# Causal attention of a fused two-layer model: three-product scores stacked in one float32r matmul, division after the value product, mask added by the matrix engine

## The chip, the cores and the metric

The kernel runs on one NeuronCore of one Trainium2 chip. The metric is the device time of one execution in microseconds (us). The engines are PE (TensorE: matmuls and transposes, results into PSUM banks of 128 partitions x 512 floats), DVE (VectorE), ACT (ScalarE), POOL (GpSimd) and SP, which issues the DMAs here. Every engine works through its own instruction list in order and waits for others by semaphores.

## The reference

The model has two layers. Layer 0 is a state-space block and a top-2 mixture of experts; layer 1 is causal attention and a top-4 mixture of experts. Only the attention of layer 1 is changed. Its input is a layer norm of x with per-batch shift and scale; x has 4 batches of 256 tokens and 256 features, and there are 16 heads of 16 features:

```python
q, k, v = (hn @ W for W in (Wq, Wk, Wv))     # 16 heads of 16; q and k turned by the rotary table
s = q @ k.T * 16 ** -0.5                     # per batch and head, 256 x 256
s = where(key > query, -inf, s)
x = x + gate * ((softmax(s) @ v) @ Wo)
```

All is float32. PE runs a float32r matmul as one record of the profile and a float32 matmul as two. Where the kernel uses float32r it splits a value a into a_hi (a as float32r) and a_lo = a - a_hi and adds the products hi*hi, hi*lo and lo*hi (the helper `mm3`, lines 190 to 194).

## The kernel before, in words

The program is a row of blocks, and all engines meet at the end of each. The block of the attention (lines 1424 to 1746) has its code by engine. Tokens are handled in 8 tiles of 128 (two per batch). What it does, in order:

- Lead: loads of the four weights, their transposes (L1445, L1452) and splits, the residual of layer 0, the layer norm and its transposes (L180) and splits.
- QKV: for each tile 18 `mm3` matmuls on PE (L1467 transposes q and k of the tile before, eight transposes); DVE applies the rotary table in four instructions (L1668, L1671 twice, L1677); ACT copies v (L1598) and the turned q and k (L1593). The 16 heads are laid out with 32 partitions a head, of which 16 hold data.
- Core: twelve units, three per batch: (first 128 queries, all 16 heads, 128 keys) and twice (last 128 queries, 8 heads, 256 keys). A unit has four banks r = 0 to 3 of 512 scores per query. Its steps are
  - scores (PE, L1499), float32 matmuls over 16 rows;
  - mask (DVE adds the triangle into PSUM, L1697), maximum (DVE, L1702), its multiple with -1/4 (DVE, L1706);
  - exponential with row sums (ACT, L1612, an instruction per head, each with a second record that reads the sum), reciprocal of the sums (DVE, L1687), product (POOL, L1574);
  - transposes of the probabilities (PE, L1516), copies to SBUF, two by ACT (L1631) and two by DVE (L1739);
  - values (PE, L1534), 32 output partitions per head; after a tile's last unit, the split (ACT L1621, DVE L1716), the projection with Wo as twelve `mm3` matmuls, and the residual (DVE L1724, L1727, L128).

The order is written by hand. PE's list is `scores(u + 1)`, then the transposes of unit u, which wait for POOL's products of u, then the projection of a finished tile, then the values of u. Scores of unit u + 1 need the banks that the exponentials of u read, so there is one set of four score banks.

Of the kernel before, what the change touches and what calls it, by code (L numbers as in the profile page):

```python
# [61 lines left out]
def build(nc, A, out):  # L62
    with ExitStack() as ctx:
# [30 lines left out]
        arena = sb("arena", [P, ARENA])  # L94
        halves = sb("halves", [P, HALVES], F32R)

# [1275 lines left out]
        take = carver()  # L1372
        w_raw = take(4, 2, D)
        prob_sb = take(4, 512)
        takeh = carver(halves, HALVES)
        w_t = takeh(3, 2, KD, D)
        w_o = takeh(2, 4, D)
        att_t = takeh(2, 4, P)
        wo_pad = take(2, AH, 32)
        qkp = take(2, 2, AH, 32)  # L1380
        r_a, r_b = (prob_sb[:, i].rearrange("p (h d) -> p h d", d=DH) for i in range(2))
        q_t = take(4, NT * P)
        k_t = take(4, NT * P)
        v_sb = take(NT, AH, 32)

        prob_t = w_raw.rearrange("p a b c -> p a (b c)")
        mx = take(4, 4)
        nmx = take(4, 4)
        rs = take(NT, AH)
        rrs = take(NT, AH)  # L1390
        otmp = take(D)

        W1 = 3 * D
        late = carver()
        late(ARENA - (E1 + 1) * W1)
        w1_raw = late(E1 + 1, 3, D)
        EARLY = 14
        assert take(1).offset % ARENA <= ARENA - (E1 + 1 - EARLY) * W1

        def load_experts(eng, e0, e1):  # L1400
            e = slice(e0, e1)
            eng.dma_start(w1_raw[:, e, 0, :], A["L1_ffn_expert_gate_w"][e].rearrange("e f h -> f e h")).then_inc(ld_w1, 16)
            eng.dma_start(w1_raw[:, e, 1, :], A["L1_ffn_expert_up_w"][e].rearrange("e f h -> f e h")).then_inc(ld_w1, 16)
            for e_ in range(e0, e1):
                eng.dma_start(w1_raw[:, e_, 2, :].rearrange("p (o f) -> p o f", o=2),
                              A["L1_ffn_expert_down_w"][e_].rearrange("(o p) f -> p o f", p=P)).then_inc(ld_w1, 16)

        names = ("ld_w dve_res pe_wt act_wt pe_qkv "
                 "act_v dve_ra dve_qk pe_qk act_qk pe_s dve_mask dve_mx dve_nm act_p pe_pt ev_pt_a "
                 "ev_pt_d pe_pv dve_rr pool_n act_at pe_wo dve_o dve_x dve_wt dve_at").split()  # L1410
        g_ = {n: sem("a_" + n) for n in names}
        (ld_wq, dve_res1, pe_wt, act_wt, pe_qkv, act_v, dve_ra, dve_qk, pe_qk, act_qk, pe_s, dve_mask, dve_mx, dve_nm, act_p, pe_pt,
         act_pt, dve_pt, pe_pv, dve_rr, pool_n, act_at, pe_wo, dve_o, dve_x, dve_wt, dve_at) = (g_[n] for n in names)
        ld_w1 = sem("ld_w1")

        wo_bank = (bank[7], bank[3])

        def tile_done(u):

            return 2 * units[u][0] + units[u][1] if u >= 0 and units[u][2][-1] == 3 else None  # L1420

        units = [(b, qt, js) for b in range(B) for qt, js in ((0, (0, 1, 2, 3)), (1, (0, 1)), (1, (2, 3)))]

        with nc.Block() as block:
            @block.sync
            def _(sp):
                for i_, nm in enumerate(("L1_attn_Wq", "L1_attn_Wk", "L1_attn_Wv", "L1_attn_Wo")):
                    sp.dma_start(w_raw[:, i_], A[nm].rearrange("(o p) d -> p o d", p=P)).then_inc(ld_wq, 16)
                sp.dma_start(w1_raw[:, E1, 0, :], A["L1_ffn_shared_gate_w"]).then_inc(ld_w1, 16)
                sp.dma_start(w1_raw[:, E1, 1, :], A["L1_ffn_shared_up_w"]).then_inc(ld_w1, 16)  # L1430
                sp.dma_start(w1_raw[:, E1, 2, :].rearrange("p (o f) -> p o f", o=2),
                             A["L1_ffn_shared_down_w"].rearrange("(o p) f -> p o f", p=P)).then_inc(ld_w1, 16)
                load_experts(sp, EARLY, E1)
# [6 lines left out]
            def _(pe):  # L1440
                pe.wait_ge(ld_wq, 64)
                for i_ in range(3):
# [5 lines left out]
                pe.wait_ge(pool_res, 2 * NT + 2)  # L1448
                for jj in range(2):
                    for j in range(2):  # L1450
                        for o in range(2):
                            last = nc.tensor.transpose(wo_bank[jj][:, (2 * j + o) * P:(2 * j + o + 1) * P],  # L1452
                                                       wo_pad[:, o, 4 * (2 * jj + j):4 * (2 * jj + j + 1), :]
                                                       .rearrange("p a b -> p (a b)"), ident)
                    last.then_inc(pe_wt, 1)
                norm_pe(pe, 2, bank[0:2])
                pe.wait_ge(dve_wt, 3)
                pe.wait_ge(norm_hT, 3 * NT // 2)

                def qk_transposes(t):  # L1460
                    pe.wait_ge(dve_qk, t + 1)
                    for s_ in range(2):
                        u = 2 * t + s_
                        if u >= 2:
                            pe.wait_ge(act_qk, u - 1)
                        for j in range(4):
                            last = nc.tensor.transpose(bank[4 + s_][:, j * P:(j + 1) * P],  # L1467
                                                       qkp[:, t % 2, s_, 4 * j:4 * j + 4, :].rearrange("p a b -> p (a b)"),
                                                       ident)
                        last.then_inc(pe_qk, 1)  # L1470

                for t in range(NT):
                    if t == 1:
                        pe.wait_ge(dve_wt, 5)
                    if t >= 2:
                        pe.wait_ge(dve_ra, 3 * (t - 1))
# [6 lines left out]
                    last.then_inc(pe_qkv, 1)  # L1483
                    if t:
                        qk_transposes(t - 1)
                qk_transposes(NT - 1)

                def scores(u):
                    b, qt, js = units[u]
                    nk = P * (qt + 1)  # L1490
                    if u == 0:
                        pe.wait_ge(act_qk, 2 * NT)
                        pe.wait_ge(dve_ra, 3 * NT)
# [11 lines left out]
                def values(u, t_done):  # L1505

                    b, qt, js = units[u]
                    for r in range(4):
                        pe.wait_ge(pool_n, 4 * u + r + 1)
                        if r < 2:  # L1510
                            if u:
                                (pe.wait_ge(act_pt, 2 * u) if r == 0 else pe.wait_ge(dve_pt, 2 * u))
# [538 lines left out]
```

## Time and profile before

| | us |
|---|---|
| median of 3 runs (lowest, highest) | 1276.69 (1270.47, 1277.27) |
| the profiled execution, its span | 1269.22, 1267.4 |
| PE busy in the span | 1089.2 (86%) |
| DVE, ACT, POOL busy | 778.6, 658.7, 425.6 |
| attention block, from its first load to the first instruction of the block behind | 860.43 to 1077.43 |

The mean granted clock of PE over the span was 0.909 of 2.4 GHz; at any time it is one of two levels, 1.2 or 2.4 GHz. Matmuls are pipelined, so the records of a stream overlap, and its pace is the distance of starts, not the length of one record. A transpose, too, is one record.

### The profile page before, as it was taken

The page shows a single profiled execution, that of the slowest core. Times are in us where ns is not written, and L with a number is a line of the kernel's source. Part 1 is how long each engine was busy: PE and PEld are TensorE (multiplying, and loading weights), DVE is VectorE, ACT ScalarE, POOL GpSimd, SP SyncE. Part 2 cuts the span into 40 slices and gives each one's busy share as a digit, 9 for nine tenths or more (in the row PEclk, how much of TensorE's full clock was granted, in tenths as well). Part 3 has the DMA queues.
Part 4 walks back from the last instruction along what each step waited for, and adds up shares of the span by engine and source line. Part 5 has one row for each costly group of instructions (what it writes and reads, how often), then busy time and mean ns, then how long its engine had stood idle before and what let it go on. Part 6 is the DMA issues. An engine that isn't in the chain of part 4 may idle for free. (4 is left out here: it accounts for less than half of the span.)

```text
span 1267.4 us, 19334 instructions
## 1 busy us (share of the span) xinstructions
PE 1089.2 (86%) x6881; PEld 898.3 (71%) x6881; DVE 778.6 (61%) x1747; ACT 658.7 (52%) x1297; POOL 425.6 (34%) x386
## 2 busy tenths in 40 slices
PE   4479999999999999999998387924999997799997
PEld 1367888878788787887886265823877676588885
DVE  3876777767766767767765630126656656655555
ACT  3248777777777677686675331303444543521221
POOL 4314236354354444444344504045032322200001
PEclk9689999999999999999999598965877877899999
DMA  7220002010020100100000812723000000600001
GB/s 267 84 80 25 29 4 64 6 61 6 4 63 6 62 5 16 52 6 22 4 6 1 206 54 96 212 79 130 1 1 1 2 1 1 192 1 1 1 1 34
DMA packets 57371, 59.62 MB, mean 47 GB/s; under 512 B 5417, under 2 KB 49165, under 8 KB 57276
## 3 DMA queue, kind: packets, MB, share of 16 engines
q1 hardware_dynamic: 55739, 54.32, 14.3%
q0 software_dynamic: 1536, 4.07, 1.0%
q8 instruction: 55, 0.90, 0.3%
q14 instruction: 41, 0.33, 0.1%
HBM read 50.06 MB, written 8.44 MB: 46 GB/s over the span
## 5 line engine op out<-in xcount | busy, mean ns | idle before, releaser
L192 PE MATMUL bank<-hT_hi,halves 128*128 128x256 f32 (+3 forms) x820 | 273.4, 333 | 16.6 <-DVEq L863 9.6
L858 DVE SCALAR_TENSOR_TENSOR arena<-bank,arena 128x255 f32<-128x255 f32 (+2 forms) x576 | 232.9, 476 | 73.4 <-ACT arena L724 73.3
L194 PE MATMUL bank<-hT_hi,halves 128*128 128x256 f32 (+3 forms) x820 | 253.7, 309 | 0.0
L193 PE MATMUL bank<-hT_lo,halves 128*128 128x256 f32 (+3 forms) x820 | 253.4, 309 | 0.0
L192 PEld LDWEIGHTS bank<-hT_hi,halves 128*128 128x128 f32 (+2 forms) x820 | 154.3, 188 | 39.3 <-issue 17.5
L744 ACT ACTIVATE bank<-bank 128x512 f32<-128x512 f32 x192 | 108.5, 583 | 106.7 <-PE bank L620 106.2
L193 PEld LDWEIGHTS bank<-hT_lo,halves 128*128 128x128 f32 (+2 forms) x820 | 154.6, 188 | 11.8 <-issue 1.6
L194 PEld LDWEIGHTS bank<-hT_hi,halves 128*128 128x128 f32 (+2 forms) x820 | 154.1, 188 | 11.1 <-issue 2.1
L872 DVE TENSOR_TENSOR arena<-bank,arena 128x512 f32<-128x512 f32 x192 | 126.6, 687 | 24.0 <-ACT bank L744 16.5
L649 PE MATMUL bank<-arena 128*128 128x256 f32 x512 | 123.0, 384 | 6.3 <-POOL arena L816 6.3
L724 ACT ACTIVATE arena<-bank,arena 128x256 f32<-128x256 f32 x192 | 98.1, 563 | 57.3 <-PE bank L194 55.6
L822 POOL TENSOR_TENSOR mod<-mod 128x512 f32<-128x512 f32 x32 | 40.9, 1277 | 240.8 <-ACT mod L750 240.8
L649 PEld LDWEIGHTS bank<-arena 128*128 128x128 f32 x512 | 97.5, 192 | 24.6 <-issue 9.2
L619 PE MATMUL bank<-halves 128*128 128x512 f32 x192 | 86.6, 451 | 14.2 <-ACT arena L773 8.0
L635 PE MATMUL bank<-arena 128*64 128x256 f32 (+1 forms) x1024 | 97.4, 331 | 0.3 <-DVE arena L872 0.3
L884 DVE SCALAR_TENSOR_TENSOR arena<-arena,bank 128x256 f32<-128x256 f32 x128 | 55.6, 477 | 68.1 <-PE bank L635 68.1
L1574 POOL TENSOR_TENSOR arena<-arena 128x512 f32<-128x512 f32 x48 | 50.1, 1043 | 133.1 <-DVE arena L1687 131.9
L816 POOL TENSOR_TENSOR arena<-arena,h 128x1024 f32<-128x1024 f32 x32 | 64.0, 1999 | 77.2 <-DVE arena L884 77.2
L635 PEld LDWEIGHTS bank<-arena 128*64 128x64 f32 x1024 | 63.1, 135 | 35.2 <-issue 11.2
L807 POOL TENSOR_TENSOR arena<-arena 128x512 f32<-128x512 f32 x64 | 65.3, 1042 | 60.9 <-ACT arena L773 60.9
L620 PE MATMUL bank<-halves 128*128 128x512 f32 x192 | 76.1, 396 | 0.0
L1946 DVE TENSOR_TENSOR arena<-bank,arena 128x512 f32<-128x512 f32 x34 | 23.6, 693 | 79.4 <-ACT arena L1915 79.2
(262 smaller groups left out, 2000.8 us busy)
## 6 DMA issues: line engine op xcount, KB each, us to landing
arena<-in_L_attn_Wx SPq DMA_DIRECT2D x8, 512.0 KB, 3.6
arena<-in_L_attn_Wz SPq DMA_DIRECT2D x8, 512.0 KB, 5.2
arena<-in_L_attn_Wout SPq DMA_DIRECT2D x8, 512.0 KB, 4.1
mod<-mod_rows SPq DMA_DIRECT2D x4, 1024.0 KB, 5.4
arena<-in_L_wmod SPq DMA_DIRECT2D x2, 1536.0 KB, 10.2
arena<-in_L_ffn_w_gate SPq DMA_DIRECT2D x8, 352.0 KB
arena<-in_L_ffn_w_up SPq DMA_DIRECT2D x8, 352.0 KB
arena<-in_L_ffn_w_down SPq DMA_DIRECT2D x8, 352.0 KB
```

The source lines that it names most:

```text
L192: nc.tensor.matmul(out, left[0], right[0], start=first, stop=False)
L193: nc.tensor.matmul(out, left[0], right[1], start=False, stop=False)
L194: return nc.tensor.matmul(out, left[1], right[0], start=False, stop=last)
L619: nc.tensor.matmul(work[u % 2][:, :], left[:, (0, 2, 1)[part]], heads, start=True, stop=False)
L620: nc.tensor.matmul(work[u % 2][:, :], left[:, 3 + kb], heads, start=False, stop=True).then_inc(pe_l, 1)
L635: last = nc.tensor.matmul((Y0, Y1)[hq][r0:r0 + HD, mm * S + kb * P:(mm + 1) * S], xd[:, kb, hh * HD:(hh + 1) * HD], m_, start=kb == 0, sto ...
L649: last = nc.tensor.matmul(OB[:, c * D:(c + 1) * D], gt[:, i % 2, m, c * P:(c + 1) * P], w_out[:, g % 2, m, :], start=m == 0, stop=m == XT - 1)
L724: nc.scalar.activation(acc[:, p_, m % 2, :], pair_of(i, p_)[:, (m % 2) * S:(m % 2 + 1) * S], ACT.Identity, bias=conv_b[:, ct:ct + 1], scal ...
L744: nc.scalar.activation(work[u % 2][:, :], work[u % 2][:, :], ACT.Exp).then_inc(act_e, 1)
L807: nc.gpsimd.tensor_tensor(xd[:, c].rearrange("p (h d) -> p h d", d=HD), xtok[:, c].rearrange("p (h d) -> p h d", d=HD), bc(dt[:, 2 * b + c ...
L858: nc.vector.scalar_tensor_tensor(out=acc[:, p_, m % 2, sh:], in0=pair_of(i, p_)[:, (m % 2) * S:(m % 2 + 1) * S - sh], scalar=conv_w[:, ct, ...
L872: nc.vector.tensor_tensor(late if part == 2 else early[:, :, part * P:(part + 1) * P], work[u % 2][:, :].rearrange("p (h t) -> p h t", h=4 ...
```

## The change

Everything stays as it is outside of the attention block, but for the place of buffers in SBUF. In it:

- q and k are split into hi and lo and laid out as 48 rows per head: [hi, hi, lo] for q, [hi, lo, hi] for k, with zeros up to 64. One float32r matmul over 48 rows then gives the three products. ACT writes the hi parts (two copies per tile), DVE the lo parts (two subtractions per tile); 16 transposes per tile instead of eight, and four copies out of PSUM instead of two, one of them by DVE. q is scaled by -1/4 in the copy, so the scores come out negated.
- The mask goes into PSUM first, by a float32r matmul of an identity with +1e30 above the diagonal (512 columns per bank); the scores are accumulated on it. DVE takes one minimum per bank, and the exponential takes scale -1 with it as bias.
- No row sums in the exponential, and no product on POOL: v has a column of ones, so the values come out with the sums beside them. A finished tile is copied out (ACT), turned back (4 transposes), divided (DVE), turned again (2 transposes), split, and projected by six matmuls instead of twelve, since no padding is left.
- The core is cut into 24 pairs of two banks instead of 12 units of four, with two sets of score banks; PE's list runs two pairs ahead with the scores and one pair behind with the values.

```diff
-                for u in range(len(units)):
-                    if u + 1 < len(units):
-                        scores(u + 1)
-                    values(u, tile_done(u - 1))
-                project(NT - 1)
+                scores(1)
+                for w in range(NW + 3):
+                    if w < NW:
+                        turn(w)
+                    if w + 2 < NW:
+                        scores(w + 2)
+                    if ended(w - 3) is not None:
+                        project(ended(w - 3))
+                    if ended(w - 2) is not None:
+                        heads_back(ended(w - 2))
+                    if 0 < w <= NW:
+                        values(w - 1)
+                    if ended(w - 2) is not None:
+                        heads_turn(ended(w - 2))
...
# scores (PE)
-                    for r in range(4):
-                        if u:
-                            pe.wait_ge(act_p, 4 * (u - 1) + r + 1)
+                    for i in range(2):
+                        if w >= 2:
+                            pe.wait_ge(act_p, 2 * (w - 2) + i + 1)
+                        nc.tensor.matmul(bank[2 * (w % 2) + i].rearrange("p (j k) -> p j k", j=len(js)), ident_r,
+                                         bc(mask_r.rearrange("p u k -> p (u k)")[:, (1 - qt) * P:2 * P].unsqueeze(1),
+                                            [P, len(js), nk]), start=True, stop=False)
+                    for i in range(2):
+                        r = 2 * rp + i
+                        rows = slice(64 * i, 64 * i + 3 * DH)
                         for i_, j in enumerate(js):
-                            last = nc.tensor.matmul(bank[r][:, i_ * nk:(i_ + 1) * nk],
-                                                    q_t[32 * r:32 * r + DH, j, (2 * b + qt) * P:(2 * b + qt + 1) * P],
-                                                    k_t[32 * r:32 * r + DH, j, 2 * b * P:2 * b * P + nk],
-                                                    start=True, stop=True)
+                            last = nc.tensor.matmul(bank[2 * (w % 2) + i][:, i_ * nk:(i_ + 1) * nk],
+                                                    q_t[rows, 2 * j + r // 2, (2 * b + qt) * P:(2 * b + qt + 1) * P],
+                                                    k_t[rows, 2 * j + r // 2, 2 * b * P:2 * b * P + nk],
+                                                    start=False, stop=j == js[-1])
...
# rotary stage: hi (ACT, per tile) and lo (DVE, per tile)
+                    for s_ in range(2):
+                        both = qk3[:, t % 2, s_, :, 0:4 * DH].rearrange("p h (c d) -> p c h d", d=DH)
+                        nc.scalar.copy(both[:, 0:2 + s_:1 + s_].bitcast(F32R),
+                                       bc(qk_f[t % 2][:, s_].unsqueeze(1), [P, 2, AH, DH])).then_inc(act_hi, 1)
...
+                    for s_ in range(2):
+                        dve.wait_ge(act_hi, 2 * t + s_ + 1)
+                        q3 = qk3[:, t % 2, s_]
+                        nc.vector.tensor_tensor(q3[:, :, (2 - s_) * DH:(3 - s_) * DH], qk_f[t % 2][:, s_], q3[:, :, 0:DH],
+                                                ALU.subtract).then_inc(dve_lo, 1)
+                    if t:
+                        k_copy(t - 1)
...
# exponentials (ACT)
-                            last = nc.scalar.activation(prob_sb[:, r, i_ * nk:(i_ + 1) * nk], bank[r][:, i_ * nk:(i_ + 1) * nk],
-                                                        ACT.Exp, bias=nmx[:, r, i_:i_ + 1], scale=DH ** -0.5,
-                                                        accum_out=rs[:, 2 * b + qt, hd:hd + 1])
+                        last = nc.scalar.activation(prob_sb[:, s_, i_ * nk:(i_ + 1) * nk], bank[s_][:, i_ * nk:(i_ + 1) * nk],
+                                                    ACT.Exp, bias=mn[:, s_, i_:i_ + 1], scale=-1.0)
...
+                    for i in range(2):
+                        if w + 1 < NW:
+                            exps(w + 1, i)
+                        if w < NW and by_act(w, i):
+                            turned(w, i)
...
# the division (DVE, once per tile)
+                    nc.vector.reciprocal(rr, o3[:, :, DH]).then_inc(dve_on, 1)
+                    dve.wait_ge(dve_on, 2 * t + 1)
+                    nc.vector.tensor_tensor(o_n, o3[:, :, 0:DH], bc(rr.unsqueeze(2), [P, AH, DH]), ALU.mult).then_inc(dve_on, 1)
```

How the instructions stand now, at three places. DVE at the end of the QKV stage and the start of the core, before (L1677 ends a tile's rotation, L1697 is the first mask):

```order
L1668 TENSOR_TENSOR arena<-bank,const 128x512
L1671 TENSOR_TENSOR arena<-bank,const 128x256 x2
L1677 TENSOR_TENSOR arena<-arena 128x32x16
L1697 TENSOR_TENSOR bank<-bank,const 128x512
L1702 TENSOR_REDUCE arena<-bank 128x4
```

and after (L1725 the lo parts, L1717 the copy of half of k, L1739 the minimum):

```order
L1703 TENSOR_TENSOR h<-bank,const 128x512
L1706 TENSOR_TENSOR h<-bank,const 128x256 x2
L1713 TENSOR_TENSOR h<-h 128x512
L1725 TENSOR_TENSOR arena<-h,arena 128x16x16 x2
L1717 CAST k_t<-bank 128x4x128 x2
L1739 TENSOR_REDUCE arena<-bank 128x4 x4
```

A tile has three more DVE instructions, and DVE waits for ACT between the rotation and the lo parts.

PE in the core, before, from the scores of one unit to the transposes of the next (L1499 scores, L1516 transposes, L1534 values):

```order
L1499 MATMUL bank<-arena 128x256 x8
L1516 MATMUL bank<-const,arena 128x128 x16
L1534 MATMUL bank<-arena 32x128 x16
L1499 MATMUL bank<-arena 128x256 x8
L1516 MATMUL bank<-const,arena 128x128 x16
```

and after, one pair with the tail of a finished tile (L1531 transposes, L1512 masks, L1519 scores, L1557 a tile turned back, L1546 values, L1564 a tile turned again):

```order
L1531 MATMUL bank<-const,arena 128x128 x8
L1512 MATMUL bank<-halves 128x512 x2
L1519 MATMUL bank<-k_t,halves 128x256 x4
L1557 MATMUL bank<-const,arena 128x128 x4
L1546 MATMUL bank<-arena 32x128 x8
L1564 MATMUL bank<-const,arena 128x128 x2
```

The transposes and the values of a pair are no longer next to each other: the scores of two pairs later stand between.

DVE in the core, before, from the last bank of a unit to the first of the next (L1706 the multiple, L1687 reciprocals, L1739 copies of turned probabilities):

```order
L1697 TENSOR_TENSOR bank<-bank,const 128x512
L1702 TENSOR_REDUCE arena<-bank 128x4
L1706 TENSOR_SCALAR arena<-arena 128x4
L1687 RECIPROCAL arena<-arena 128x4 x2
L1739 COPY arena<-bank 128x512 x2
L1697 TENSOR_TENSOR bank<-bank,const 128x2x128
```

and after (L1745 the copy, L1753 and L1755 the division of a tile, L1761 its lo part):

```order
L1745 COPY arena<-bank 128x512
L1739 TENSOR_REDUCE arena<-bank 128x2 x3
L1753 RECIPROCAL arena<-bank 128x16
L1755 TENSOR_TENSOR arena<-bank,arena 128x256
L1739 TENSOR_REDUCE arena<-bank 128x2
L1761 TENSOR_TENSOR halves<-bank,halves 128x256
```

Masks, multiples and per-bank reciprocals are gone; a division per tile has come.

## Rows read from the trace of the kernel before

**Rows 1.** Busy times by stage (windows: start:end length, engines' busy, clock, DMA).
```profile
860.43:882.78 22.35, 8.70 (x36) 7.13 (x36) 18.87 (x43) 10.47 (x19) 16.98 (x20) 0.50 0.46 148
882.78:912.22 29.44, 27.38 (x208) 26.94 (x208) 17.47 (x34) 11.78 (x26) 0.00 (x0) 0.90 0.05 19
912.22:1077.43 165.21, 150.20 (x928) 119.19 (x928) 102.51 (x248) 75.79 (x289) 50.08 (x48) 0.74 0.00 1
1077.43:1267.40 189.97, 174.23 (x820) 143.87 (x820) 103.82 (x249) 48.90 (x92) 12.81 (x16) 0.96 0.13 38
```

**Rows 2.** PE's largest wait in the core: total us, times, longest.
```profile
PEld bank L1499 <- ACT arena L1612: 18.7, 29, 1.3
```

**Rows 3.** PE's timeline through one unit (start, us, line, count, idle before).
```profile
968.29 2.46 PE L1534 MATMUL bank<-arena 128*32 128x128 f32 x32
...
973.51 1.44 PE L1499 MATMUL bank<-arena 16*128 16x256 f32 x4 [0.20 <-ACT arena L1612]
974.87 3.93 PE L1516 MATMUL bank<-const,arena 128*128 128x128 f32 x16
...
981.20 2.46 PE L1534 MATMUL bank<-arena 128*32 128x128 f32 x32
```

**Rows 4.** Timeline rows that give the pace of PE's kinds of work.
```profile
889.02 0.28 PE L194 MATMUL bank<-halves,hT_lo 128*128 128x256 f32 x1
889.14 0.28 PE L192 MATMUL bank<-halves,hT_hi 128*128 128x256 f32 x1
...
889.86 1.04 PE L1467 MATMUL bank<-const,arena 128*128 128x128 f32 x8
...
943.47 2.71 PE L1499 MATMUL bank<-arena 16*128 16x128 f32 x24
...
1068.17 4.50 PE L1534 MATMUL bank<-arena 128*32 128x128 f32 x32
...
1094.23 0.40 PE L194 MATMUL bank<-hT_hi,halves 128*128 128x512 f32 x1
1094.46 0.40 PE L192 MATMUL bank<-hT_hi,halves 128*128 128x512 f32 x1
```

**Rows 5.** ACT's timeline: copies of 512, exponentials of 256 and of 128.
```profile
890.50 1.08 ACT L1593 COPY arena<-bank 128x512 f32<-128x512 f32 x2
...
941.37 0.47 ACT L1612 ACTIVATE arena<-bank,arena 128x256 f32<-128x256 f32 x1 [2.26 <-DVE arena L1706]
...
941.84 0.46 ACT L1612 ACTIVATE arena<-bank,arena 128x256 f32<-128x256 f32 x1
...
954.13 0.37 ACT L1612 ACTIVATE arena<-bank,arena 128x128 f32<-128x128 f32 x1 [2.64 <-DVE arena L1706]
...
954.49 0.36 ACT L1612 ACTIVATE arena<-bank,arena 128x128 f32<-128x128 f32 x1
```

**Rows 6.** DVE's timeline: one tile's rotation and the start of the next tile's.
```profile
899.17 0.69 DVE L1668 TENSOR_TENSOR arena<-bank,const 128x512 f32<-128x512 f32 x1 [0.95 <-PE bank L194]
...
900.55 0.69 DVE L1677 TENSOR_TENSOR arena<-arena 128x512 f32<-128x512 f32 x1
...
902.20 0.69 DVE L1668 TENSOR_TENSOR arena<-bank,const 128x512 f32<-128x512 f32 x1 [0.95 <-PE bank L194]
```

**Rows 7.** DVE's and POOL's groups in the core: count, busy, mean ns, idle before.
```profile
L1574 POOL TENSOR_TENSOR arena<-arena 128x512 f32<-128x512 f32 x48 | 50.1, 1043 | 133.1 <-DVE arena L1687 131.9
L1702 DVE TENSOR_REDUCE arena<-bank 128x2 f32<-128x512 f32 x32 | 22.1, 692 | 1.1
L1697 DVE TENSOR_TENSOR bank<-bank,const 128x256 f32<-128x256 f32 x32 | 13.4, 418 | 0.0
```

**Rows 8.** Busy of the score matmuls (L1499) and clock in three stretches (PE, PEld, clock, DMA).
```profile
970.70:974.20 3.50, 3.10 (x15) 2.18 (x16) 1.00 0.00 0
974.20:981.00 6.80, 0.74 (x2) 0.03 (x1) 0.50 0.00 0
981.00:988.00 7.00, 3.38 (x32) 3.03 (x32) 0.99 0.00 0
```

More of the change, by code:

```diff
@@ L1373, in build @@
+        take = carver(arena2, ARENA2)
         w_raw = take(4, 2, D)
+        v_sb = take(NT, AH, 32)
+        prob_at = take(1).offset % ARENA2
         prob_sb = take(4, 512)
-        takeh = carver(halves, HALVES)
[L1376 to L1400, printed above, removed]
+        prob_t = take(4, 512)
@@ new lines, in build @@
+        ot_sb = take(512)
+        o_n = take(AH, DH)
+        mn = take(4, 4)
+        rr = take(AH)
+        otmp = take(D)
+        QK3 = 64
+        qk3 = arena2[:, prob_at:prob_at + 2 * 2 * AH * QK3].rearrange("p (i s h d) -> p i s h d", i=2, s=2, h=AH)
+        takeh = carver(halves, HALVES)
+        w_t = takeh(4, 2, KD, D)
+        att_t = takeh(2, KD, P)
+        q_t = takeh(8, NT * P)
+        ident_r = takeh(P)
+        mask_r = takeh(2, P)
+        r_a, r_b = (h[:, 2 * i:2 * i + 2].rearrange("p a (h d) -> p (a h) d", d=DH) for i in range(2))
@@ L1414, in build, with ended @@
         ld_w1 = sem("ld_w1")
[L1416 to L1422, printed above, removed]
+        pairs = [(b, qt, js, rp) for b in range(B) for qt, js in ((0, (0, 1, 2, 3)), (1, (0, 1)), (1, (2, 3))) for rp in range(2)]
+        NW = len(pairs)
+        def ended(w):
+            return 2 * (w // 6) + (w % 6 == 5) if 0 <= w < NW and w % 6 in (1, 5) else None
@@ L1441, in _ @@
                 pe.wait_ge(ld_wq, 64)
-                for i_ in range(3):
+                for i_ in range(4):
                     for k in range(KD):
@@ new lines, in turn @@
+                def turn(w):
+                    for i in range(2):
+                        pe.wait_ge(act_p, 2 * w + i + 1)
+                        if w:
+                            wait_turned(pe, w - 1, i)
+                        for blk in range(4):
+                            last = nc.tensor.transpose(bank[4 + i][:, blk * P:(blk + 1) * P],
+                                                       prob_sb[:, 2 * (w % 2) + i, blk * P:(blk + 1) * P], ident)
+                        last.then_inc(pe_pt, 1)
@@ L1530, in values @@
+                def values(w):
+                    b, qt, js, rp = pairs[w]
+                    t = 2 * b + qt
+                    if w % 6 in (0, 2) and t:
+                        pe.wait_ge(act_ot, t)
+                    for i in range(2):
+                        r = 2 * rp + i
+                        wait_turned(pe, w, i)
                         for i_, j in enumerate(js):
-                            hd = 4 * j + r
                             for kb in range(qt + 1):
@@ L1638, in qkv_lo @@
                 def qkv_lo():
-                    for i_ in range(3):
+                    for i_ in range(4):
                         dve.wait_ge(act_wt, i_ + 1)
@@ L1744, in _ @@
-                heads_lo(NT - 1)
-                residual(NT - 1)
-        take = carver()
+                for w in range(2):
+                    maxima(w, 0)
+                    maxima(w, 1)
+                for w in range(NW + 3):
+                    if ended(w - 3) is not None:
+                        heads_lo(ended(w - 3))
+                    if w < NW and not by_act(w, 1):
+                        turned(w, 1)
+                    if w + 2 < NW:
+                        maxima(w + 2, 0)
+                    if ended(w - 2) is not None:
+                        normalise(ended(w - 2))
+                    if w + 2 < NW:
+                        maxima(w + 2, 1)
+                    if ended(w - 3) is not None:
+                        residual(ended(w - 3))
```

369 lines of the change are left out of this document (179 added, 190 removed).

## The prediction

> **What bounds the kernel now.** I read the busy times by stage first [rows 1]. The attention block is 217 us of the span: a lead of 22.35, the QKV stage of 29.44 and the core of 165.21. The experts' block behind it starts when all engines are through and is not changed. In the core PE is busy for 150.20 of 165.21 us, DVE for 102.51, ACT for 75.79, POOL for 50.08. So PE is the bound there, but at a mean clock of 0.74: at the upper level its work would be about 111 us. The waits come second: PE's largest one is the score matmuls' for the exponentials of the unit before, 18.7 us [rows 2]. PE's timeline of a unit [rows 3] shows 12.91 us from values to values: scores in groups of four records that end in 0.2 us waits, then 16 transposes in 3.93, the projection, the values in 2.46.
>
> Third I read the clock against what PE does [rows 8]. From 970.7 to 974.2 PE ran almost nothing but the 16-row score matmuls (3.10 of 3.50 us) and the clock was at 2.4 GHz; then it fell, and for the next 6.8 us, which held the 16 transposes and the projection and hardly a score, it was 1.2; then it rose, for values and scores. The fall comes behind the scores, in nearly every unit.
>
> **The core after, on PE.** Prices at the upper level, from [rows 3, 4]: eight transposes 1.04; a float32r matmul of 256 columns 0.12 (start to start), of 512 columns 0.235; the 16 value records of a pair 1.23 (32 take 2.46). A pair with 256 keys then costs eight transposes 1.04, two masks 0.47, four scores 0.48, values 1.23: 3.22 us. A pair with 128 keys has eight score matmuls of 128 columns, a kind that has no row: from below half of the 256-column price, 0.06; from above what float32 takes now for the same score, two records at 2.71/24, 0.23. I take 0.12, the price of the nearest row of the same type: 1.04 + 0.47 + 0.96 + 1.23 = 3.70. A tile's tail is six transposes, 0.78, and six matmuls of 256, 0.72: 1.5. In all 16 x 3.22 + 8 x 3.70 + 8 x 1.5 = 93.1 us.
>
> Does another engine take over? ACT: an exponential of 256 now costs 0.47 with its sum, of 128 0.36 [rows 5]; without the sum it costs less, from below about half a 512-copy, 0.25. Even at the full price a pair with 256 keys is 4 x 0.47 + 1.5 copies x 0.54 + a third of a tile's two copies, 0.3 = 3.0 us, one with 128 keys 8 x 0.36 + 0.8 + 0.3 = 4.0, both under PE's with its tail (3.7 and 4.2). DVE has two reductions of 0.69, half a copy, and a third of a tile's division, split and residual, six instructions of at most 0.69: 3.1. POOL is out: its 48 products of 1.04 us [rows 7] stood between exponentials and transposes, and the mask additions (0.42 on 256 columns) and multiples between scores and exponentials. These hid only partly behind PE, as the waits say.
>
> Does the order hide the latencies? Scores of pair w+2 need the banks that the exponentials of w read, and these are done a turn before PE comes to them. The values of w-1 need copies of transposes that are a turn old. In a tail PE turns the tile back, runs the values of 1.2 us, and only then needs DVE's division (0.6 us with its reciprocal); the projection comes a turn later. What is queued behind these waits on ACT (the tile's copy waits for the values of w-2, with the next exponentials behind it) is needed about 1 us later than it comes. So I put waits at 5%, 4.5 us.
>
> Then the ends. Filling: first scores 1.4, a minimum 0.7, four exponentials 1.0 and the hand-overs, less the second pair's scores that PE does meanwhile, and a first turn without values: 4 us. Draining: from the last values ACT's copy 0.6, four transposes 0.5, division 0.6, two transposes 0.3, two splits 0.8, six matmuls 0.9, residual 1.3, nine hand-overs of about 0.1, all by the prices above: 6 us. At the start the clock will fall as it does now, since PE waits for the last tile's copies: 2.5 us. Core: 93.1 + 4.5 + 4 + 6 + 2.5 = 110.1, against 165.2: -55.1 us.
>
> **The clock is the term that decides this.** 93.1 us holds only if it stays at 2.4 GHz. For it: the 16-row matmuls behind which it fell are gone; in their place are float32r matmuls over 48 and 128 rows, and the QKV stage, whose work is of that kind with transposes between, ran at 0.90 with its slow start included [rows 1]. Against it: transposes are a third of a pair, and [rows 8] have them at the lower level.
> The Trainium skill has a rule against the change here: "TensorE: Matmul & The Clock Gate", Part 4, PE-mode transpose, says that transposes do not count as work that keeps the clock up. By that rule a third of each pair would work towards the lower level; this trace, where the clock rose at 981 after a stretch of transposes and a projection, neither settles nor refutes it.
>
> **QKV and lead.** Now a tile takes 3.03 us (899.17 to 902.20 [rows 6]), of which PE fills all. After, DVE has per tile the rotation as now, 2.07 (899.17 to the end of L1677), then waits for ACT's first hi copy (0.6, priced as a 512 copy [rows 5]), two lo parts of 0.42 (as L1697 on 256 [rows 7]), the second behind the second hi copy, so 1.65 in all, and the copy of half of k, 0.69 (a DVE pass over a full bank, as L1702 [rows 7]): 4.45 us. PE has 18 x 0.12 + 16 x 0.13 = 4.2, ACT 0.4 + 1.2 + 1.6 = 3.2. So DVE sets the pace and eight tiles cost 8 x 1.42 = 11.4 more; the last tile's lo parts, 16 transposes instead of eight and copies add 1.1: +12.5. The bounds are PE's own 4.2 with nothing else late (+10) and a hi copy that costs 0.3 more for its scattered writing, twice a tile (+17). In the lead a fourth split of weights by ACT and DVE stands before the norm's square root: one transpose group and copy, +0.9; POOL's three fills end about when they do now.
>
> **Sum.** -55.1 + 12.5 + 0.9 = -41.7 on the span of 1267.4: 1225.7; outside of the span lie 1.8 us (1269.22): 1227.5. The median of the runs shown is 1276.69, 7.5 above the profiled run; I carry a third of that over: 1230. The experts' block costs nothing new: its first weights are still loaded in the lead, and the rest at its own start.
>
> **Rivals.**
> - *Clock as now* (0.15). If the clock goes on alternating at 0.74, PE's 93.1 become 126, the core 143, and the time 1269 - 22 + 13 = 1260. For it: transposes and 32-column values are as many as before. Against it: what preceded the falls is gone.
> - *The loop over two pairs* (0.12). Exponentials, scores, minimum, exponentials of the pair two later: 2.4 on ACT with a copy between, 0.9 and 0.95 on PE, 1.4 on DVE, 0.5 of hand-overs are 6.1 us for two pairs, under PE's 6.4. If hand-overs are dearer, or each wait is paid in full, a pair takes 4.6 us instead of 3.3: core 24 x 4.6 + 8 x 1.5 + 10 = 132, time 1269 - 33 + 13 = 1249. For it: the margin is thin. Against it: the 0.2 us waits now come with one bank set, and there will be two.
> - *Clock low throughout* (0.09), the case on the other side. At 1.2 GHz, 16 transposes take 3.93 [rows 3], 32 value records 4.50 [rows 4], and float32r doubles: a pair is 1.97 + 0.94 + 0.96 + 2.25 = 6.1 (256 keys) or 7.1, a tail 3.0, in all 24 x 6.1 + 8 x 1.0 + 24 = 178, core 192, time 1269 + 27 + 13 = 1309. The point: the clock decides the sign from a mean of about 0.69 down, where 93.1/0.69 + 17 eats up all but the 13 us that QKV and lead cost. Against it: the falls of the clock now come behind scores, not behind transposes and values, and a projection, of which there are still eight, came before its rise. The rule of the Trainium skill named above ("TensorE: Matmul & The Clock Gate", Part 4) would give this case at its worst.
>
> **How the numbers follow.** The forecast, clock up and PE supplied, has 0.62; 0.02 is left for what I have not seen. Its own range is 1213 (no waits, QKV +10, nothing carried over) to 1245 (128-column scores at 0.23, +7; QKV +17; waits 10%). The two middle rivals reach to 1260. Range: 1210 to 1262. A difference of 0.5%, 6 us, is about what a measurement of this kernel tells from none. The forecast and the two middle rivals are all faster by more, less a little of the first rival's upper side: 0.87; within 0.5%: 0.04; slower: 0.09.
>
> **What would show it.** In the trace after: the core at about 110 us with a mean clock over 0.9; eight transposes in about 1.04; no POOL in the core; DVE's starts of rotations 4.4 us apart, with waits for ACT in front of the lo parts; the 128-column scores' pace. Wrong if the clock in the core is still near 0.75, if PE shows waits for exponentials above 10 us, or if the QKV stage takes over 50 us.

## The result, and the profile after

The changed kernel takes 1216.72 us in the median (1214.07 to 1221.72, 4 runs) beside 1276.86 for the kernel before (1270.47 to 1277.27, 4 runs): a ratio of 0.9545, 95% interval 0.9502 to 0.9588. It is faster by 4.5%; 1230 was forecast, with 1210 to 1262 as range. Its profiled execution took 1214.07 us, with a span of 1212.1.

The stages of that execution (lead, QKV stage, core, experts). The columns are those of [rows 1]: the stretch and its length, busy time and number of instructions of PE, of PE's weight loads (PEld), of DVE, ACT and POOL, then the granted clock as a share of 2.4 GHz, the DMA's busy share and GB/s:

```profile
856.13:879.31 23.18, 7.84 (x33) 6.30 (x33) 19.11 (x43) 10.83 (x21) 16.07 (x19) 0.50 0.46 143
879.31:919.38 40.07, 34.67 (x272) 32.89 (x273) 27.47 (x56) 23.69 (x49) 0.00 (x0) 0.94 0.04 13
919.38:1022.30 102.92, 97.36 (x848) 77.29 (x848) 57.20 (x108) 67.58 (x181) 0.00 (x0) 0.99 0.01 1
1022.30:1212.10 189.80, 175.02 (x820) 144.56 (x820) 103.74 (x249) 48.69 (x92) 12.80 (x16) 0.95 0.13 38
```

Against [rows 1] the core is 62.3 us shorter (165.21 to 102.92), the QKV stage 10.6 longer, the lead 0.8 longer, the experts the same. The block starts 4.3 us earlier, behind code that is the same in both; the kernels below share that code too and start the block between 856.1 and 865.3, so this is chance. In the core three things go together. The mean clock is 0.99 in place of 0.74. PE's busy time times its clock, an estimate of its work at the upper level, falls from 150.20 x 0.74 = 111.1 to 97.36 x 0.99 = 96.4 us. And its idle time falls from 15.0 to 5.6. So 39.1 us of the 62.3 (150.20 - 111.1) are the clock, 14.7 less work, 9.5 fewer waits; the 1.0 us that the clock still costs after is the rest. A mean over the whole stage is a rough measure. Added up in stretches of 0.5 us, the work is 108.8 and 97.2 us, and the 62.3 are 41.3 for the clock, 11.6 less work and 9.4 fewer waits: after, the clock is low only in the last 2 us of the core, where PE has next to nothing to do.

PE's timeline through a pair with 256 keys, the counterpart of [rows 3], and the scores of a pair with 128 (start, us, line, shape, count):

```profile
927.70 1.54 PE L1546 MATMUL bank<-arena 128*32 128x128 f32 x16
929.17 1.09 PE L1531 MATMUL bank<-const,arena 128*128 128x128 f32 x8
930.02 0.71 PE L1512 MATMUL bank<-halves 128*128 128x512 f32 x2
930.66 0.51 PE L1519 MATMUL bank<-k_t,halves 48*128 48x256 f32 x4
931.10 1.54 PE L1546 MATMUL bank<-arena 128*32 128x128 f32 x16
...
942.71 0.67 PE L1519 MATMUL bank<-k_t,halves 48*128 48x128 f32 x8
943.32 1.54 PE L1546 MATMUL bank<-arena 128*32 128x128 f32 x16
```

From start to start: values 1.47, transposes 0.85, masks 0.64, scores 0.44, together 3.40 us, with no wait between them; eight scores of 128 columns take 0.61. The largest waits in the core, the counterpart of [rows 2] (total us, times, longest):

```profile
DVE arena L1739 <- PE bank L1519: 25.0, 23, 2.1
...
PEld bank L1531 <- ACT arena L1643: 2.0, 3, 0.8
```

DVE waits for PE now, and PE for the exponentials 2.0 us in all, where it was 18.7.

### The profile page after: what moved, and what is told of

Same layout as the page of the kernel before. It is cut to its first block and busy times, and to the rows that moved or that the text cites. A ratio compares the mean times of both kernels' runs of the same rounds, so it can differ in the third digit from the quotient of the medians.

```text
span 1212.1 us, 19022 instructions
## 1 busy us (share of the span) xinstructions
PE 1040.5 (86%) x6861; PEld 859.2 (71%) x6861; DVE 744.0 (61%) x1630; ACT 663.0 (55%) x1215; POOL 375.0 (31%) x337
## 5 line engine op out<-in xcount | busy, mean ns | idle before, releaser
L876 DVE TENSOR_TENSOR arena<-bank,arena 128x512 f32<-128x512 f32 x192 | 126.5, 687 | 23.7 <-ACT bank L748 16.3
L811 POOL TENSOR_TENSOR arena<-arena 128x512 f32<-128x512 f32 x64 | 65.3, 1044 | 60.4 <-ACT arena L777 60.4
L160 POOL TENSOR_TENSOR h<-h,mod 128x256 f32<-128x256 f32 x32 | 26.9, 874 | 163.4 <-DVE h L154 163.4
L1969 ACT ACTIVATE arena<-bank 128x512 f32<-128x512 f32 x34 | 20.3, 597 | 96.6 <-PE bank L198 96.6
```

Source lines behind the costliest of these rows:

```text
L811: nc.gpsimd.tensor_tensor(xd[:, c].rearrange("p (h d) -> p h d", d=HD), xtok[:, c].rearrange("p (h d) -> p h d", d=HD), bc(dt[:, 2 * b + c ...
L876: nc.vector.tensor_tensor(late if part == 2 else early[:, :, part * P:(part + 1) * P], work[u % 2][:, :].rearrange("p (h t) -> p h t", h=4 ...
```

## The experiments

All are compared by the core's length, since the code ahead of the block, the same in every kernel, ended between 856 and 865 us from run to run. Each core is that of one profiled execution; the changed kernel's was 102.92 us in both of the two that it has. What was to be settled: why the clock is up now, what each of the other parts is worth, and whether the mask belongs on PE.

**The clock: how many rows the scores use.** Theory: the matmuls over 16 rows bring the clock down. Rivals: waiting, type, or their place. In the kernel before, three runs change the rows alone. The edit for 128 rows is below; `before_rows64` takes `64 * (r // 2):64 * (r // 2) + 64`, and `before_rows32` takes `32 * r:32 * r + 32`, of which the upper 16 hold zeros:

```diff
-                                                    q_t[32 * r:32 * r + DH, j, (2 * b + qt) * P:(2 * b + qt + 1) * P],
-                                                    k_t[32 * r:32 * r + DH, j, 2 * b * P:2 * b * P + nk],
+                                                    q_t[0:P, j, (2 * b + qt) * P:(2 * b + qt + 1) * P],
+                                                    k_t[0:P, j, 2 * b * P:2 * b * P + nk],
```

> The kernel before with one edit: the float32 score matmuls contract over all 128 rows instead of 16 (four heads are added up, so the scores are other numbers; instructions, columns, waits and order are the same). Theory (the 16-row score matmuls pull the clock down): the mean clock of the core goes from 0.74 to over 0.95, PE's 150 us become about 115, part of the gain turns into waits, core 125 to 145, time 1237 to 1257. Rival (the clock falls because PE waits for the exponentials, or because of transposes and 32-column values): clock about 0.74, core 163 to 167, time as before.

> The kernel before with the score matmuls over 32 rows, the 16 of the head and the 16 zeros below it: same result. Theory (rows decide): between the kernel before and the one over 128 rows, clock 0.74 to 0.85, time 1255 to 1277. Rival (rows do not matter): as before within 4 us, clock 0.74. If zeros count less than data this kernel stays as before while that over 128 rows does not.

> The kernel before with scores that contract over 64 rows, two heads and their empty rows together: other numbers, the same instructions. At 32 rows (16 of them zero) the core's clock was 0.74, at 128 (64 of them zero) 0.96. If the clock follows the rows in use, it lies between, 0.80 to 0.93, the core at 148 to 160 us and the time at 1252 to 1264; if there is a step between 16 and 64 rows, it is at 0.95 to 0.97, the core at 144 to 148 and the time at 1246 to 1251.

The core in the three, in the order 128, 64, 32 (windows, columns as above):

```profile
908.78:1054.12 145.34, 120.89 (x928) 98.99 (x928) 102.25 (x248) 75.92 (x289) 50.10 (x48) 0.96 0.00 1
```
```profile
908.47:1066.16 157.69, 138.65 (x928) 111.54 (x928) 102.20 (x248) 75.80 (x289) 50.10 (x48) 0.83 0.00 1
```
```profile
910.00:1076.04 166.04, 150.81 (x928) 119.10 (x928) 102.51 (x248) 75.91 (x289) 50.09 (x48) 0.74 0.00 1
```

Same 928 records, same other engines, and the clock goes 0.96, 0.83, 0.74. The times: 1248.19 us (ratio 0.983, 0.9784 to 0.9876), 1259.46 (0.9917, 0.9887 to 0.9948), 1268.90 (0.9989, 0.9962 to 1.0017). The theory's numbers came at 128 rows, but for a core of 145.3 where 145 was the most and for PE's 120.9 us in place of about 115. At 64 rows the first answer came, with the clock between. Waiting isn't what sets the three apart: PE idles 24.4 us at 128 rows, 19.0 at 64, 15.2 at 32. The Trainium skill, "TensorE: Matmul & The Clock Gate", Part 1, What's actually happening, has the clock follow how busy PE has been; here, of the same list, the execution with the most idle time has the highest clock, so that busy time alone does not tell it. Whether 32 rows did nothing because half are zeros, or because the step lies higher, these runs don't tell.

`before_fp32r_rows16` keeps 16 rows and makes the scores float32r:

```diff
-        q_t = take(4, NT * P)
-        k_t = take(4, NT * P)
+        take(8, NT * P)
+        q_t = takeh(4, NT * P)
+        k_t = takeh(4, NT * P)
```

(`takeh` gives a float32r buffer.)

> The kernel before with queries and keys kept as float32r, so that its scores still contract over 16 rows but in one pass: other numbers. By its records, 256 columns go from about 0.36 us to 0.12 and 128 columns from 0.11 to 0.06, some 19 us less PE work at the upper level (111 to 92). Theory 'rows': the clock stays at 0.70 to 0.80 since the rows stay empty; PE is busy for about 123 us, the waits for the exponentials grow, core 138 to 153 us, time 1242 to 1257. Rival 'type': it is float32 over few rows that lowers it; the clock is over 0.93 and the core 115 to 130 us, bound by VectorE's 102 us and the chain between the engines, time 1219 to 1234. Third: the time doesn't change, since the chain scores, mask, minimum, exponentials, products binds and PE only fills it.

```profile
915.71:1067.02 151.31, 112.81 (x800) 92.39 (x800) 102.14 (x248) 75.92 (x289) 50.10 (x48) 0.79 0.00 1
```

1255.4 us, ratio 0.9867 (0.9835 to 0.9898). The clock stays low without float32, as the theory said, so float32 is not needed for it. PE's work is 112.81 x 0.79 = 89 us, and it idles 38.5, more than in any other run: the time went into waits, and whether these hold the clock down here as well, this run doesn't tell. At 128 rows 24.4 us of waits went with a clock of 0.96.

`rows16_nomask` is the changed kernel with 16 rows put back, and without the mask's matmuls:

```diff
-                        rows = slice(64 * i, 64 * i + 3 * DH)
+                        rows = slice(64 * i, 64 * i + DH)
...
```

> The changed kernel with scores over 16 rows (the product of the high parts alone) and without the mask: other numbers, and PE has the mask's 11 us less to do. Theory 'rows': what brings the clock down is matmuls that fill 16 of the 128 rows, wherever they stand; the core's mean clock is then under 0.85, and with 84 us of PE work at the upper level and 6 us idle the core lasts 105 us or more, though there is less to do. Rival 'long stretch': the clock fell in the kernel before because such matmuls filled stretches of 3 us on end; here they come in pieces of 0.5 to 0.7 us between transposes and values over 128 rows, the clock stays at 0.93 or more and the core at 88 to 94 us.

1210.04 us (0.9498, 0.9464 to 0.9533). The last 4 us of its QKV stage, its core, and two stretches of 5 us in it:

```profile
922.00:926.00 4.00, 3.06 (x16) 2.68 (x17) 1.09 (x2) 3.63 (x6) 0.00 (x0) 0.57 0.00 0
...
926.00:1020.86 94.86, 89.69 (x800) 73.99 (x800) 56.20 (x108) 66.26 (x182) 0.00 (x0) 0.93 0.01 2
...
931.00:936.00 5.00, 5.00 (x29) 3.80 (x29) 3.27 (x5) 4.80 (x14) 0.00 (x0) 0.50 0.00 0
...
941.00:946.00 5.00, 5.00 (x49) 4.12 (x47) 3.76 (x8) 4.13 (x12) 0.00 (x0) 1.00 0.01 3
```

The clock is low at the start, where it fell before the first score was run (0.57 from 922 to 926), and then stays at 2.4 GHz, over 16 rows. So the first theory, rows wherever they stand, falls here, and the rival's clock came (0.93, with a core of 94.9 where 88 to 94 was expected). Few rows cost the clock in the order of the kernel before, where they make up 3.10 of 3.50 us, and not here, in pieces of 0.5 to 0.7 us between transposes and values. The 48 rows aren't needed for the clock of the changed kernel. What keeps it up must then lie in the rest of the change, and its order is the likely part; whether it is the small pieces in that order or its fewer waits (PE idles 5.2 us here) isn't taken apart. In `one_ahead` below, with 48 rows, small pieces and more waits, the clock is 0.90. No run has float32 scores in the changed order, so what the stacked product is worth by itself there isn't shown.

**The products on POOL.** `before_no_division` leaves the division out of the kernel before (neither reciprocals nor products; the transposes wait for the exponentials):

```diff
-                        pe.wait_ge(pool_n, 4 * u + r + 1)
+                        pe.wait_ge(act_p, 4 * u + r + 1)
...
```

> The kernel before without POOL's products and DVE's reciprocals: the probabilities stay undivided (the division is left out altogether). Theory (late division by itself is a small part): the transposes of each unit start about 1.3 us earlier, 12 times, but PE is the bound and the clock stays near 0.74: core 150 to 163, time 1260 to 1275. Rival (the products on POOL held the core up): core below 140, time below 1250.

> The kernel before with both: scores over 128 rows, and no products with the reciprocals: other numbers, the division is left out altogether. Alone, the rows made the core 20 us shorter (165.2 to 145.3, PE idle 24 us in it) and the missing products 3 us (162.3). If the products were hidden behind the slow PE and come out with the clock up, the core falls to 125 to 137 us and the time to 1229 to 1241; if the two only add, it is 142 and 1245. What is then left to the changed kernel's 102.9 is scores in one pass and the order with two sets of banks.

Alone: 1266.56 us (0.9964, 0.9941 to 0.9987), the core 162.27 in place of 165.21, both as the theory had it. With 128 rows as well:

```profile
915.94:1053.18 137.24, 117.36 (x928) 97.21 (x928) 93.33 (x200) 75.79 (x289) 0.00 (x0) 0.99 0.00 1
```

1243.64 us (0.9784, 0.9749 to 0.9819). With the clock up the products are worth 8.1 us by the core (145.3 to 137.2), not 2.9. That lies just outside the first answer (137), closer than to the 142 of the second, and speaks for a slow PE having hidden most of them. The times don't settle it: 1243.64 lies between the two answers, 1241 and 1245, and the interval of its ratio overlaps with that of 128 rows alone (0.9784 to 0.9876). PE still idles 20 us there.

**Scores two pairs ahead.** `one_ahead` is the changed kernel with the scores on PE, and the minima on DVE, one pair ahead in place of two. The two sets of banks stay and are used in turn:

```diff
-                    if w + 2 < NW:
-                        scores(w + 2)
+                    if w + 1 < NW:
+                        scores(w + 1)
...
```

> The changed kernel with the scores of one pair ahead in place of two, the same result. Theory: the second set of score banks is what keeps PE supplied; with one pair ahead only the values of a pair (1.54 us) lie between its scores and its transposes, while the minimum (0.69) and a bank's exponentials (0.85 to 1.15) with their hand-overs take about 2 us and the second bank follows a good 0.7 later: 0.5 to 1.5 us more idle PE in each of 24 pairs, core 115 to 139 us, time 1229 to 1255. Rival: PE is so much the bound that it hides them also then: core under 107 us, time 1214 to 1224.

1246.01 us (0.9811, 0.9775 to 0.9847). Its core, and its waits, for exponentials (L1642) and for ACT's copies of turned probabilities (L1650):

```profile
922.99:1054.92 131.93, 110.47 (x848) 83.46 (x848) 57.02 (x108) 66.93 (x182) 0.00 (x0) 0.90 0.00 1
```
```profile
ACT arena L1642 <- DVE arena L1738: 57.2, 24, 3.9
...
PEld bank L1531 <- ACT arena L1642: 22.3, 23, 2.7
...
PE bank L1531 <- ACT arena L1650: 14.8, 18, 2.5
```

The theory's numbers came: two pairs ahead are worth 29 us of core. Idle goes from 5.6 to 21.5 us, the waits of PE's weight loads for exponentials from 2.0 to 22.3 (they run beside the matmuls, so this is no part of the 21.5), and the clock costs another 11; it is low in the first 15 us of the core (0.50 from 928 to 938) and again in two later places. Not all of it need be the distance. ACT's list was left as it is, and there the copies of one pair stand behind the exponentials of the next: 14.8 us of waits are for these copies. How much of the 29 us another order on ACT would save, no run shows. Nor is the second set of banks tested by itself, since this run has it too.

**The mask.** `mask_on_dve` takes the mask's matmuls out of the changed kernel and lets DVE add the mask as before, on the diagonal blocks; `mask_on_dve_2` is the same kernel beside the changed one, which ran as `after_again`:

```diff
-                        nc.tensor.matmul(bank[2 * (w % 2) + i].rearrange("p (j k) -> p j k", j=len(js)), ident_r,
-                                         bc(mask_r.rearrange("p u k -> p (u k)")[:, (1 - qt) * P:2 * P].unsqueeze(1),
-                                            [P, len(js), nk]), start=True, stop=False)
...
+                    nc.vector.tensor_tensor(s3[:, :, qt * P:nk], s3[:, :, qt * P:nk],
+                                            bc(neg_mask.unsqueeze(1), [P, nj, P]), ALU.subtract).then_inc(dve_mask, 1)
...
```

> The changed kernel with the mask back on VectorE: no mask matmuls, an addition of the triangle per bank before the minimum. Theory (PE bounds the core, the mask matmul itself buys little): PE loses 48 x 0.235 = 11 us of work, DVE gains 32 x 0.42 + 16 x 0.68 = 24 us and the loop over two pairs gets 1.1 us longer, so the two nearly cancel: core 98 to 108 us (102.9 now), clock still near 1.0, time 1211 to 1223. Rival (the mask in PSUM is the core of the gain): the additions come back onto the path, core about 127, time about 1240.

> The changed kernel itself, as a control beside the others measured on the same chip: core 101 to 105 us with a clock of 0.97 to 1.0, ratio to the kernel before 0.950 to 0.959. If its block starts at another place than 856 us, the 4 us that the first trace showed in unchanged code are chance.

> The changed kernel with the mask added by VectorE, now beside the changed kernel on the same chip. The core is to be 5 to 8 us shorter than that of after_again (95 to 97 us) and the time with it, 0.4% to 0.6% under it. The rival: the core's clock of 0.95 against 0.99 was chance or comes back as something else, and both times are the same within 2 us.

The first time it took 1212.43 us (0.9538, 0.9491 to 0.9586). The time lies in the theory's range, but the core of 95.6 us was below its 98 to 108: the two sides did not nearly cancel. The second time, beside the changed kernel, it took 1211.86 (0.9515, 0.9489 to 0.9542) against 1219.61 (0.9595, 0.9565 to 0.9624). The core of `after_again` is 102.92 us at 0.99, its ratio just above the 0.950 to 0.959 expected; its block starts at 857.7. The core of `mask_on_dve_2`:

```profile
927.79:1023.98 96.19, 89.60 (x800) 73.46 (x800) 80.49 (x156) 67.62 (x181) 0.00 (x0) 0.94 0.01 2
```

It is 6.7 us shorter than `after_again`'s 102.92. PE loses 96.4 - 89.60 x 0.94 = 12 us of work; DVE gains 23 and is still not full (80.49 of 96.19); the rest is given back at the start, where the clock falls:

```profile
927.00:932.00 5.00, 2.02 (x20) 1.74 (x20) 3.99 (x7) 3.31 (x9) 0.00 (x0) 0.85 0.00 0
932.00:937.00 5.00, 4.73 (x22) 3.16 (x20) 4.50 (x8) 4.49 (x15) 0.00 (x0) 0.50 0.01 3
937.00:942.00 5.00, 5.00 (x33) 3.88 (x32) 2.78 (x6) 3.02 (x8) 0.00 (x0) 0.62 0.00 0
942.00:947.00 5.00, 5.00 (x50) 4.12 (x49) 4.29 (x11) 3.29 (x8) 0.00 (x0) 1.00 0.00 0
```

So the mask in PSUM, one of the three parts that the title names, costs about 7 us by the core: it loads the engine that binds to spare one that doesn't. Of the versions that leave nothing out the one with the mask on DVE is the fastest, faster than both kernels; the two intervals beside each other don't overlap.

`diag_mask` keeps the matmul, for the diagonal blocks alone, and writes a score matmul for each 128 keys:

```diff
-                        nc.tensor.matmul(bank[2 * (w % 2) + i].rearrange("p (j k) -> p j k", j=len(js)), ident_r,
-                                         bc(mask_r.rearrange("p u k -> p (u k)")[:, (1 - qt) * P:2 * P].unsqueeze(1),
-                                            [P, len(js), nk]), start=True, stop=False)
+                        nc.tensor.matmul(bank[2 * (w % 2) + i].rearrange("p (j k) -> p j k", j=len(js))[:, :, qt * P:nk],
+                                         ident_r, bc(mask_r[:, 1].unsqueeze(1), [P, len(js), P]), start=True, stop=False)
...
+                            for kb in range(qt + 1):
...
```

> The changed kernel with the mask's matmul on the diagonal blocks alone, the same result: for the 16 pairs with 256 keys a mask matmul has 256 columns in place of 512 (0.12 in place of 0.235 us, two in a pair: 3.8 us less on PE), and a score of 256 columns becomes two of 128 with the same weights loaded twice. If PE's columns are what counts, the core is 99 to 100 us and the time 0.2% to 0.4% under the changed kernel's. Rival: the four more weight loads in a pair are not hidden, and the core stays at 102 to 105 us.

1222.23 us (0.9615, 0.9585 to 0.9645), against the expectation. Its core, two stretches of 5 us, and PE at the masks and the scores of a pair with 256 keys:

```profile
927.25:1033.15 105.90, 101.09 (x912) 85.02 (x912) 57.19 (x108) 67.62 (x182) 0.00 (x0) 0.93 0.01 2
...
927.00:932.00 5.00, 4.07 (x26) 2.84 (x27) 2.60 (x5) 3.62 (x12) 0.00 (x0) 0.82 0.02 3
932.00:937.00 5.00, 5.00 (x30) 4.43 (x30) 1.98 (x3) 4.14 (x13) 0.00 (x0) 0.50 0.00 0
...
944.47 0.48 PE L1512 MATMUL bank<-halves 128*128 128x256 f32 x2
944.88 0.67 PE L1519 MATMUL bank<-k_t,halves 48*128 48x128 f32 x8
945.48 0.66 PE L1557 MATMUL bank<-const,arena 128*128 128x128 f32 x4
```

PE's work falls by some 2 us (101.09 x 0.93 = 94.0 against 96.4), not by 3.8: two masks take 0.41 from start to start in place of 0.64, but eight half scores 0.60 where four whole ones took 0.44, which gives most of it back. In the execution profiled, the fall of the clock at the start takes more than what is left; the half scores alone would not have made the core longer. The fall is not the mask's doing: up to 932.3 us, the clock already down, this kernel's PE has the same instructions as the changed one, which stayed at 1.00. The clock of `diag_mask` around its fall, then that of the changed kernel from the same place on:

```profile
929.00:930.00 1.00, 0.82 (x9) 0.53 (x8) 1.00 (x3) 0.69 (x3) 0.00 (x0) 1.00 0.00 0
930.00:931.00 1.00, 0.50 (x3) 0.50 (x4) 1.00 (x2) 1.00 (x5) 0.00 (x0) 0.62 0.00 0
```
```profile
919.00:924.00 5.00, 3.55 (x27) 2.40 (x28) 2.72 (x5) 3.62 (x12) 0.00 (x0) 1.00 0.01 3
924.00:929.00 5.00, 4.63 (x39) 3.33 (x37) 3.17 (x5) 5.00 (x16) 0.00 (x0) 1.00 0.00 0
```

What decides it there, where PE waits for the last tile's copies and the first exponentials, stays open.

**What the 62 us are made of**, along one path of kernels. Another order of steps would share them out differently, and the step to 128 rows only stands for the clock: the change gets it back with 48 rows, and `rows16_nomask` with 16.

| core, us | kernel |
|---|---|
| 165.2 | before |
| 145.3 | 128 rows: the clock |
| 137.2 | and no products on POOL |
| 131.9 | the changed kernel one pair ahead: float32r scores, pairs on two sets of banks, division per tile, mask on PE |
| 102.9 | two pairs ahead |
| 96.2 | and the mask back on DVE |

## Why the prediction was right, point by point

- *What bounds the core*: right. PE at its low clock was the bound, the waits for the exponentials came second, and both went. For the clock the prediction reasoned that the 16-row matmuls are gone and 48 and 128 rows stand in their place. `before_rows128` bears out that 16 rows were what lowered it in the order of before. `rows16_nomask` shows that more rows were not needed in the new order. So the outcome is right, and the reason only half of it: the prediction didn't weigh what the order does to the clock.
- *The three rivals*. "Clock as now" and "clock low throughout" fall with the 0.99. The rule that stood beside the last (the Trainium skill, "TensorE: Matmul & The Clock Gate", Part 4, PE-mode transpose) doesn't decide here: transposes are 0.85 of each 3.40 us, and the clock stays up beside them. "The loop over two pairs" stayed hidden: PE's waits for the exponentials are 2.0 us. `one_ahead` shows that such a chain was the real danger. That its core is 131.9 us and the rival's 132 is in part chance, since the rival priced dearer hand-overs and not another order.
- *The core's size*: 110.1 forecast, 102.9 measured. Work was 93.1 against 96.4: values took 1.47 in place of 1.23 a pair (in the trace after, a group of 16 records lasts 1.54 us and one of 32 lasts 2.48, so half of a group of 32 was no price for 16), masks 0.64 for 0.47, but eight scores of 128 columns 0.61 for 0.96 (the lower bound, 0.06 each, nearly held) and transposes 0.85 for 1.04. The four terms beside the work (waits 4.5, fill 4, drain 6, clock at the start 2.5, together 17.0) were the mis-sized ones: what is left beside the work is 102.9 - 96.4 = 6.5, of which 5.6 are idle time. Up to the first values, the fill left PE idle for 1.4 us (busy 6.89 of 8.32), with 4 forecast. The waits between took 0.05 (busy 88.36 of 88.41), with 4.5 forecast. The drain, from the end of the last values (1016.1) to 1022.3, lasted 6.2 us, with 6 forecast, but PE works for 2.1 of it, a tile's tail that had been counted among the work as well. The clock did not fall at the start in either execution of the changed kernel; in `diag_mask` it did, behind the same instructions, so the 2.5 us that this term didn't cost are luck as far as these runs show.
- *The QKV stage*: +10.6 against +12.5. The step is as told; DVE waits for ACT ahead of the lo parts (DVE's timeline of a tile, idle time before in brackets):

```profile
908.38 0.68 DVE L1703 TENSOR_TENSOR h<-bank,const 128x512 f32<-128x512 f32 x1
...
911.13 0.95 DVE L1725 TENSOR_TENSOR arena<-h,arena 128x256 f32<-128x256 f32 x2 [0.69 <-ACT arena L1630]
912.00 0.68 DVE L1717 CAST k_t<-bank 128x512 fp32r<-128x512 f32 x1
912.60 0.68 DVE L1703 TENSOR_TENSOR h<-bank,const 128x512 f32<-128x512 f32 x1
```

  A tile takes 4.22 us from rotation to rotation, with 4.45 forecast. (The forecast's own terms, 2.07, 1.65 and 0.69, add up to 4.41; over eight tiles that is 0.3 us.)
- *The sum*: on the span 1225.7 was forecast and 1212.1 came. Of the 13.6 us between, the core is 7.2, the QKV stage 1.9, the earlier start of the block 4.3, lead and experts 0.2. The 4.3 are chance, and without them the span would have been 1216.4.
- *The range*. For its lower end, 1213, the forecast names no waits, QKV +10 and nothing carried over. These take 4.5, 2.5 and 2.5 from 1230 and give 1220.5, not 1213. The 1216.72 measured lies below what these terms reach, and within the whole range.
- *What the prediction did not weigh*: it priced the mask's matmuls at 0.47 a pair, 11 us in all, and did not ask whether DVE, which the change frees, could do the mask for less. It could, by 6.7 us of core.

## What to carry to other kernels

Read the granted clock beside PE's busy time: a PE that is busy for 91% of a stage at a clock of 0.74 has about a quarter of its busy time to give back, and long stretches of matmuls over few rows were the place to look here. Issue the scores two pairs ahead when the chain from scores over minimum to exponentials is longer than what PE has to do between; here that was worth 29 of 62 us, with ACT's list as it stands. And when a change moves work to the engine that binds, price that move by itself: the other parts of the change can pay for it unseen.

## What was not expected of the hardware

- The same 928 records, with 16 rows (and 16 zero rows), 64 and 128 rows, had a mean clock of 0.74, 0.83 and 0.96, although PE idled longest in the last.
- Where PE waits at the start of the core, the clock fell in `diag_mask` (0.82, then 0.50) and not in the changed kernel, behind the same instructions: some 5 us (busy time times what the clock lacked, over the first 15 us).
